# Combining expert results inside the scan's first block, with another order of row scatters

## The diff under test

- Row scatters (b0, b1): 36 scatters ahead of the first return, then three per five returns, in place of 24 ahead and one per return.
- A token's row in `token_y` moves, so that the four tokens of one SBUF partition lie together: a load takes 2 KB a partition at a stretch in place of four times 512 bytes.
- b0 no longer combines its results. The first block of mamba loads and adds them batch by batch and normalises in four groups of 1, 2, 2 and 3 batches; VectorE writes two normalised tiles of a batch, ScalarE the other two.
- The decay rates (softplus, cumulative sums) move from the end of mamba's first block into the first stage of the scan's block.
- Operands of the scan that had 64 rows are padded to 128.
- At the end of b1 SyncE loads the first choice, ScalarE the second on its own queue.
- In attention the division by q's sum moves from ahead of the transposes to the mixed result, written by VectorE in place of ScalarE's copy.

```diff
 # expert phases, GpSimd
-for n in range(W):
+for n in range(LEAD if shared else W):          # LEAD = 36; LAG was 24
     scatter(n)
-    if shared and n >= LAG:
-        send_back(n - LAG)
+if shared:
+    scattered = LEAD
+    for j in range(NB):
+        send_back(j)
+        while scattered < min(W, LEAD + 3 * (j + 1) // 5):
+            scatter(scattered)
+            scattered += 1
...
-for j in range(W - LAG, NB):
-    send_back(j)
+if not final:
+    return
 # the last phase: ScalarE's queue loads the second choice
+for k in range(GROUP):
+    act.wait_ge(y_stored[k], stored0[k] + stores[k])
+for n in range(1, choices * BATCHES, 2):
...
+    act.dma_start(got[n % SLOTS][:], token_y[TOKENS + b * SEQ:TOKENS + (b + 1) * SEQ, :]
+                  .rearrange("(p t) d -> p t d", p=P)).then_inc(result_loaded[n % SLOTS], 16)
 # rows of token_y
+tile = np.arange(2 * TILES)[None, :]
+return SEQ * (tile // BT) + BT * np.arange(P)[:, None] + tile % BT
 # attention
-pe.wait_ge(q_ready, b + 1)
+pe.wait_ge(q_exped, b + 1)
...
-act.activation(sequence(mix, b), tiles(bank[7][:]), ACT.Copy).then_inc(kept, 1)
+v.tensor_tensor(heads(sequence(mix, b)), bank[7][:]..., by_head(qrec[r][:]), ALU.mult).then_inc(kept, 1)
...
-front_own(v.reciprocal(head[:], head[:]))
-v.tensor_tensor(heads(qx[p][:]), heads(qx[p][:]), by_head(head[:]), ALU.mult).then_inc(q_ready, 1)
+v.reciprocal(qrec[p][:], head[:]).then_inc(q_ready, 1)
 # mamba's first block
+for b in range(BATCHES):                         # SyncE
+    wait(sp, results_added, b - LOADS + 1)       # LOADS = 4
+    for c in range(2):
+        sp.dma_start(got[b % LOADS][c][:], token_y[...]...).then_inc(results_loaded[b % LOADS], 16)
+for b in range(BATCHES):                         # GpSimd
+    pool.tensor_tensor(part, part, got[b % LOADS][0][:], ALU.add).then_inc(first_added, 1)
-row_norm(v, own, stats[:], rstd[:], shift[:], D, inner_scope, "mamba_in")
+for g, (begin, end) in enumerate(((0, 1), (1, 3), (3, 5), (5, 8))):   # VectorE
+    for b in range(begin, end):
+        v.tensor_tensor(part, part, got[b % LOADS][1][:], ALU.add).then_inc(results_added, 1)
+        ... bn_stats of four tiles
+    row_norm(v, own, stats[:, part, :], rstd[:, part], shift[:, part], D, ..., scaled)
+    for b in range(begin, end):
+        for tile in range(BT * b, BT * b + by_dve):                   # by_dve = 2
+            last = normed(v, xn[:, tile, 0:D], tile, X[:, tile, :])
 # the scan's block, first stage
+if not scan:
+    sum_rates()                                  # TensorE; ScalarE: decays()
 spread(j, 0)
```

More of the change, by code:

```diff
@@ L47 @@
 TAPS = 4
-PADS = 6
+PADS = 8
 EPS = 1e-5
@@ L59 @@
 AHEAD = 7
-LAG = 24
+LEAD = 36
 DEEP = 4
@@ L64 @@
 BEHIND = 5
+LOADS = 4
 FIRST, LATER, EARLY = 2, 4, 6
@@ L509, in moe @@
             if shared:
-                tagged, rows_tagged, used_by_pool, sent = s2("tagged"), s("rows_tagged"), s("used_by_pool"), s("sent")
+                tagged, rows_tagged = s2("tagged"), s("rows_tagged")
+            if final:
+                used_by_pool, sent = s("used_by_pool"), s("sent")
                 result_loaded = [s(f"result_loaded{k}") for k in range(SLOTS)]
@@ L547, in moe @@
                 y = [t(f"y{k}", [P, D]) for k in range(GROUP)]
-                got = [t(f"got{k}", [P, BT, D]) for k in range(SLOTS if shared else 0)]
+                got = [t(f"got{k}", [P, BT, D]) for k in range(SLOTS if final else 0)]
                 front = Front(scope, f"{name}_next", True, wgB, (6, 7), 1, GATHERED) if name == "a1" else None
@@ L768, in _ @@
                         turn(TURNS - 1, True)
+                        if final:
+                            for k in range(GROUP):
+                                act.wait_ge(y_stored[k], stored0[k] + stores[k])
+                            for n in range(1, choices * BATCHES, 2):
+                                if n >= SLOTS:
+                                    act.wait_ge(used, (n - SLOTS) // 2 + 1)
+                                b = n // choices
+                                act.dma_start(got[n % SLOTS][:], token_y[TOKENS + b * SEQ:TOKENS + (b + 1) * SEQ, :]
+                                              .rearrange("(p t) d -> p t d", p=P)).then_inc(result_loaded[n % SLOTS], 16)
                         if front:
@@ L1007, in _ @@
                                     v.wait_ge(used_by_pool, n)
-                                if k % choices == choices - 1 and not final:
-                                    for t_ in range(BT):
-                                        v.bn_stats(one(stats, BT * b + t_), one(X, BT * b + t_))
                     @block.sync
@@ L1055, in _ @@
                             sp.wait_ge(cleared_b, 16 * 4)
-                        if not shared:
+                        if not final:
                             return
@@ L1061, in send, with _ @@
                                          X[:, bass.ds(BT * b, BT), :]).then_inc(sent, 16)
-                        for n in range(choices * BATCHES):
+                        for n in range(0, choices * BATCHES, 2):
                             if n >= SLOTS:
[L1065 to L1074, removed]
+                                sp.wait_ge(used_by_pool, (n - SLOTS) // 2 + 1)
+                            b = n // choices
+                            sp.dma_start(got[n % SLOTS][:], token_y[b * SEQ:(b + 1) * SEQ, :]
+                                         .rearrange("(p t) d -> p t d", p=P)).then_inc(result_loaded[n % SLOTS], 16)
+                        @turns(sp, BATCHES)
+                        def _(b):
+                            sp.wait_ge(used, b + 1)
+                            send(b)
+                        sp.wait_ge(sent, 16 * BATCHES)
                     @block.gpsimd
@@ L1163, in attention @@
                 kbias, ksum, krec = ([t(f"{n}{p}", [P, 1]) for p in range(2)] for n in ("kbias", "ksum", "krec"))
+                qrec = [t(f"qrec{p}", [P, BT * HEADS]) for p in range(2)]
                 kmax, head, means = t("kmax", [P, 1]), t("head", [P, BT * HEADS]), t("means", [P, D])
@@ L1351, in stage @@
                                 j, p = front
-                                front_own.start(7 * j)
+                                front_own.start(6 * j)
                                 v.wait_ge(k_done, j + 1)
@@ L1371, in stage @@
                             if back:
+                                v.wait_ge(mixed, b + 1)
+                                wait(v, q_ready, b + 1)
+                                v.tensor_tensor(heads(sequence(mix, b)), bank[7][:].rearrange("p (h d) -> p h d", d=HD), by_head(qrec[r][:]), ALU.mult) \
+                                    .then_inc(kept, 1)
                                 v.wait_ge(kept, b + 1)
@@ L1448, in t @@
                 return sb(scope, f"mamba_{n}", shape, dt)
-            normed_rows, columns, columns_copied, all_columns = s("normed_rows"), s("columns"), s("columns_copied"), s("all_columns")
+            normed_rows, normed_by_dve, columns, columns_copied = s("normed_rows"), s("normed_by_dve"), s("columns"), s("columns_copied")
+            results_loaded = [s(f"results_loaded{k}") for k in range(LOADS)]
+            first_added, results_added, scaled, rates_split = s("first_added"), s("results_added"), s("scaled"), s("rates_split")
             dt_done, u_done, u_ready = s("dt_done"), s("u_done"), s("u_ready")
@@ L1473, in mamba, with columns_of @@
                 xdec, ytmp = t("xdec", [P, INNER]), t("ytmp", [P, INNER])
-                carry_dec = t("carry_dec", [STATE, INNER])
+                carry_dec = t("carry_dec", [P, INNER])
                 def tiles(ap):
                     return ap.rearrange("p (t d) -> p t d", t=BT)
+                dt_bank = bank[7][:, 0:TILES * MH]
+                cs_bank, last_bank = (bank[5][:, n * TILES * MH:(n + 1) * TILES * MH] for n in range(2))
+                def columns_of(j):
+                    return xT_all[:, bass.ds(j * SEQ, SEQ)]
                 with ExitStack() as inner_scope, nc.Block(no_gpsimd_drain=True) as block:
-                    xw = [sb(inner_scope, f"mamba_xw{p}", [P, BT, D]) for p in range(2)]
-                    xT = [sb(inner_scope, f"mamba_xT{p}", [P, SEQ]) for p in range(2)]
-                    dt_bank = bank[6][:, 0:TILES * MH]
+                    got = [[sb(inner_scope, f"mamba_got{k}_{c}", [P, BT, D]) for c in range(2)] for k in range(LOADS)]
+                    groups = ((0, 1), (1, 3), (3, 5), (5, 8))
+                    by_dve = 2
                     @block.sync
@@ L1487, in _ @@
                         clear_last_phase(sp)
+                        for b in range(BATCHES):
+                            wait(sp, results_added, b - LOADS + 1)
+                            for c in range(2):
+                                sp.dma_start(got[b % LOADS][c][:], token_y[c * TOKENS + b * SEQ:c * TOKENS + (b + 1) * SEQ, :]
```

(140 more changed lines are left out.)

34 lines of the change are left out of this document (8 added, 26 removed).

## What the kernel has to compute

```python
x = x + 0.5 * expert_a(ln(x))   # each token through one of 8 experts, 128 -> 256 -> 128, gelu
x = x + attention(ln(x))        # linear attention, 16 heads of 8; softmax of q over a head, of k over tokens
x = x + 0.5 * expert_a(ln(x))
x = x + 0.5 * expert_b(ln(x))   # shared expert 128 -> 512 -> 128, silu, plus the top 2 of 8 experts
x = x + mamba(ln(x))            # causal convolution, chunked scan with decays, gated, normalised, projected
x = x + 0.5 * expert_b(ln(x))

# inside expert_b
gates, idx = top_k(u @ gate_w.T, 2); gates = softmax(gates)
out = shared(u) + sum over the two choices of gate * expert[idx](u)
```

## Where the time went without the edit

| | |
|---|---|
| time, median of 3 (lowest to highest) | 1237.77 us (1234.3 to 1240.06) |
| time of the profiled execution | 1244.79 us |
| span of the profiled execution | 1242.9 us |
| mean granted TensorE clock | 0.872 of full |
| TensorE matmuls busy | 904.5 us (73%) |
| VectorE busy | 672.3 us (54%) |
| ScalarE busy | 495.6 us (40%) |
| GpSimd busy | 557.6 us (45%) |
| return scatters, line 1104 | 142, 138.2 us busy |
| row scatters of the same phases, line 1098 | 128, 126.3 us busy |

### One profiled run, no edit

How to read it: one execution, slowest core, us unless ns; L and a number is a source line. 1 busy time by engine, 2 the same in 40 slices (tenths; PEclk the granted TensorE clock), 3 DMA queues, 4 the chain that set the end, 5 groups by cost and what they waited for, 6 DMA issues and landing times. The chain is left out here.

```text
span 1242.9 us, 21964 instructions
## 1 busy us (share of the span) xinstructions
PE 904.5 (73%) x5928; PEld 756.7 (61%) x5929; DVE 672.3 (54%) x2383; ACT 495.6 (40%) x996; POOL 557.6 (45%) x561
## 2 busy tenths in 40 slices
PE   4028957755018869998896367999986799988891
PEld 3016745645007656897796356767765767987891
DVE  6773378874763464143343731877776660343443
ACT  4004535645004555353343144445432754443450
POOL 1017661100036725377764304767650025577754
PEclk9558978978558989999998587999986999999996
DMA  5944510000005502132222300000001002222227
GB/s 182 391 178 107 143 42 1 1 1 1 0 19 129 136 20 55 31 87 78 77 83 83 87 0 1 2 1 0 1 1 68 1 16 57 66 79 77 81 60 211
DMA packets 85322, 82.47 MB, mean 66 GB/s; under 512 B 12960, under 2 KB 76192, under 8 KB 83968
## 3 DMA queue, kind: packets, MB, share of 16 engines
q1 hardware_dynamic: 71936, 52.68, 15.4%
q0 software_dynamic: 13312, 28.91, 7.2%
HBM read 42.30 MB, written 39.25 MB: 66 GB/s over the span
## 5 line engine op out<-in xcount | busy, mean ns | idle before, releaser
L1104 POOL DMA_INDIRECT token_y<-b_y,b_goes_to x142 | 138.2, 973 | 98.8 <-ACT b_y L752 67.7
L661 PE MATMUL bank<-b_bxT,b_bw 128*128 128x128 f32 x1136 | 154.9, 280 | 24.5 <-DVE b_bxT L930 24.3
L661 PEld LDWEIGHTS bank<-b_bxT,b_bw 128*128 128x128 f32 x1136 | 137.8, 192 | 34.0 <-DVE b_bxT L930 33.7
L670 PE MATMUL bank<-w2B,b_hT 128*128 x1136 | 150.5, 276 | 0.0
L1098 POOL DMA_INDIRECT sorted_b<-xn,b_pos x128 | 126.3, 986 | 38.8 <-issue 36.5
L670 PEld LDWEIGHTS bank<-w2B,b_hT 128*128 128x128 f32 x1136 | 138.0, 192 | 0.7 <-issue 0.2
L745 ACT ACTIVATE b_hT<-bank 128x512 f32<-128x512 f32 x142 | 84.9, 598 | 113.6 <-PE bank L661 112.7
L930 DVE COPY b_bxT<-bank 128x128 f32<-128x128 f32 x142 | 40.9, 288 | 139.5 <-PE bank L654 139.4
L1098 POOL DMA_INDIRECT sorted_a<-xn,a_pos x32 | 31.0, 968 | 133.0 <-DVE a_pos L877 123.6
L752 ACT ACTIVATE b_y<-bank,b_gate_in 128x128 f32<-128x128 f32 x142 | 52.2, 368 | 58.7 <-PE bank L670 56.7
L924 DVE COPY b_bw<-w1B 128x512 f32 x142 | 62.6, 444 | 16.4 <-issue 12.2
(11 more groups left out here) (481 smaller groups left out, 2136.9 us busy)
## 6 DMA issues: line engine op xcount, KB each, us to landing
b_rows_in<-sorted_b SPq DMA_DIRECT2D x142, 65.0 KB, 1.9
b_got<-token_y SPq DMA_DIRECT2D x32, 256.0 KB, 5.4
a_rows_in<-sorted_a SPq DMA_DIRECT2D x78, 64.5 KB, 2.1
slot_y<-a_y SPq DMA_DIRECT2D x78, 64.0 KB
sorted_b<-xnT SPq DMA_DIRECT2D x4, 1170.0 KB, 19.6
w1B<-in_b_w SPq DMA_DIRECT2D x2, 2048.0 KB, 15.3
sorted_a<-xnT POOLq DMA_DIRECT2D x4, 645.0 KB, 16.3
slot_y<-xnT SPq DMA_DIRECT2D x3, 832.0 KB, 15.6
```

Source lines behind the costliest of these rows:

```text
L661: last = pe.matmul(bank[2 + q][:, c * P:(c + 1) * P], bw1[k % DEEP][:, c * P:(c + 1) * P], bxT[q][:], start=True, stop=True)
L670: last = pe.matmul(bank[6 + q][:, 0:D], hT[q][:, c * P:(c + 1) * P], w2[:, bass.ds(e, 1), c, :], start=(c == 0), stop=(c == NC - 1))
L1104: pool.indirect_dma_start(token_y, bass.IndirectOffsetOnAxis(ap=goes_to[j % GROUP][:], axis=0), y[j % GROUP][:], None) \
```

## On the chip

The kernel now needs 3.1% less time.

| | before | changed |
|---|---|---|
| time, median (lowest to highest) | 1238.91 us (1234.3 to 1240.51) | 1198.36 us (1193.3 to 1206.58) |
| time of the profiled execution | 1244.79 us | 1206.58 us |
| span of the profiled execution | 1242.9 us | 1204.7 us |
| mean granted TensorE clock | 0.872 | 0.862 |

The ratio is 0.9685, with a 95% interval from 0.9619 to 0.9751: about 40 us less. The two profiles differ by 38.2 us. The profiled execution of the changed kernel is the longest of its four, and that of the kernel before (1244.79 us) is longer than all four timed ones, so the stretches of both are on the long side.

The account below looks back on a forecast made before the run. GpSimd's alternating scatters were taken to bound part of both shared-expert phases, TensorE the rest; 1238 - 30 - 13 - 3 - 2 = 1190 us. It predicted 1191 us, 8 in 10 between 1175 and 1212.

Parts of the forecast that it names:

- The scatters: Both shared-expert phases: GpSimd needs 1.97 us a block instead of 2.47, almost TensorE's pace; 15 us saved each.
- the way to end slower: If 36 scatters come late, TensorE waits up to 15 us a phase; entry gaining nothing, about 1265 us; slower 0.03.
- The entry to the scan: Between first phase and scan: combining batch by batch starts TensorE near 688 us, projections end near 729; 13 us saved.
- The rates: Between first phase and scan: the softplus chain, about 10 us, moves behind the first convolution.
- The padding: In the scan: padding operands to 128 rows costs next to nothing.
- The end and attention: End: four-token rows and second queue save perhaps 3 us; attention: one multiply off the transposes' path, 2 us.

## Afterwards

### Why the prediction came near, and which step of it was wrong

The main cause of the 40 us gain is the order of the scatters. In the kernel before, about half of each shared expert phase (79 of 155 us in the second) was bound by GpSimd, which issued one row scatter and one return per block of 128 rows, 2.5 us a block, where TensorE needs 1.9. With 36 scatters ahead and three per five returns TensorE sets the pace: 71 blocks in 136.5 us are 1.92 us each. Put into the kernel before by itself, this order of scatters took 35 us off (1204.1 against 1239.1 us), and the two phases fell from 154.5 and 155.1 us to 136.8 and 137.3.

- **The scatters: right in mechanism, 15 us a phase forecast, 18.0 and 17.8 measured.** The forecast kept back 3 us a phase because the eight result buffers might run short near the end. They did not: TensorE was busy for 135.1 of the 136.5 us of the first phase, and in the profile's groups its wait for the turned rows before the first layer, over both phases, fell from 24.5 us to 0.5. So the way to end slower that the forecast named, TensorE waiting because the 36 scatters come out too late, did not occur either.
- **The entry to the scan: wrong in sign. Forecast 13 us less, measured 14.6 us more.** The step that failed is that VectorE's adds and four normalisations would hold the last batches to about 715 us "so the projections end near 729", 55 us behind the last return. VectorE nearly kept to that: its last normalised tiles were out 45 us behind the last return, 41 forecast. The projections ended 83 us behind it. The forecast passed over ScalarE's queue: the change gives ScalarE two normalised tiles of every batch, and puts those of the next batch behind the Gelu, which waits for the projections of the batch before. So from the fourth batch on one batch at a time was in work, 6.9 us each. TensorE idled between, its granted clock, at either 1.2 or 2.4 GHz, was 0.62 of full in the mean of the stretch where it had been 0.89, and the same 160 matmuls took 65.6 us in place of 31.0. With the normalisation moved ahead of the Gelu and nothing else touched, one of the last batches took 3.05 us, the stretch 40.7 us, and the kernel 1182.2 us in place of 1198.4; the projections then ended 58 us behind the last return, near the 55 of the forecast. With the combination put back to its old place the kernel took 1180.1 us.
- **The rates: nearly right.** From the end of the projections to the first convolution it was 12.6 us and is 4.4, so 8.2 of the forecast 10 us went behind the convolution. The rest of the entry lost more than that.
- **The padding: "next to nothing" was wrong.** It took 8 us off the scan, 168.1 to 160.2 us; with it undone alone the convolutions took 168.0 us again and the kernel, by the medians, 9 us more (the intervals of the ratios overlap).
- **The end and attention: right.** 27.2 to 24.7 us where 3 us were forecast, and 92.1 to 89.8 where 2 us were. From the issue of the last return to the end, the two profiles with the old loads show 26.0 and 26.3 us and the four with the new ones 23.1 to 23.7; which of the two changes there brings it, the longer rows or the second queue, is not shown.

So the forecast of 1191 us (its terms add up to 1190) was 7 us from the measured 1198 by luck: two thirds of the entry's miss of about 28 us were made up by other terms that gained more than forecast: 8 us of the padding, 6 of the scatters, and some 4 in stretches of which the forecast said nothing.

The Trainium skill says in "PSUM — Partial Sum Buffer", section "Engine vs sequencer instructions", that ScalarE's queue is strictly first in, first out. The trace agrees: each ready normalisation started only behind the Gelu, ahead of which ScalarE had idled up to 4.1 us for the projections.

What stays open is the difference between 25 us (the entry in the two profiles) and 16 us (the medians) for the moved normalisation. The profiled execution of the changed kernel was the longest of its four, with the lowest mean granted clock (0.862, the others 0.868 to 0.874), and that of the other kernel the shortest of its four, with the highest (0.878), so part of it is the choice of executions. The kernel with operands of 64 rows has the same entry and shows 85.1 us for it, but in its own longest execution, at 0.862 again. In which stretch the shorter executions gain is not shown.

### What to carry to other kernels

When work is shared out to a second engine, write down that engine's queue in order and look for a step that another engine needs next standing behind a wait for that same engine's result: work that is ready must stand ahead of such a wait. Where one queue issues two kinds of transfers, count how many of each a unit of work needs and send ahead what only has to be early enough; here that was worth 35 us of 40. A change in several parts can end near its forecast with one part lost, so compare stretch by stretch and not only the total.

### What the runs showed of the hardware that was not expected

Matmuls whose operand has 64 rows or columns among others of 128 cost TensorE time at each change of shape. With 64 rows the next matmul started about 0.09 us later at such a change (205 ns against 112 ahead of the product with the carried state, 307 against 216 behind it), 8.8 us at the 93 places that the traces show, in a stretch that was about 8 us of 168 longer. Operands widened to 128, with zeros in one of the two factors, were faster in all six profiles: the scan's convolutions took 168.1, 168.0 and 168.0 us without the padding, 160.2, 161.2 and 159.3 us with it. The Trainium skill states in "TensorEngine Tiling (Array Packing)", section "Key Properties", that changing the tiling mode drains TensorE. The later starts above fit this, but no trace here shows the mode itself.

The order of one queue cost twice. While one batch at a time was in work (694.4 to 722.4 us of the changed kernel's profile), TensorE stood idle for about 2 us ahead of each batch's transposes, the clock granted over that stretch was 0.70 of full, and the projections of one batch took 3.4 to 3.8 us. With the batches overlapped those idle times were gone, the clock was 0.96 and the projections took 1.97 us.
